# Tail of a two-layer graph kernel: root jobs, norm cells and the second norm of the last but one chunk are re-ordered

### What is the reference?

```python
def _layernorm(x, axis=-1, eps=1e-05):
    m = jnp.mean(x, axis=axis, keepdims=True)
    v = jnp.var(x, axis=axis, keepdims=True)
    return (x - m) / jnp.sqrt(v + eps)

# layer 0: eight Euler steps over the dense adjacency
h = einsum('bnd,ed->bne', x, fc_in_w) + fc_in_b
h = h + dt * (alph * 0.5 * (einsum('nm,bmd->bnd', adj, h) - h) + h @ w_eff - h + x)   # 8 times

# layer 1: attention over 256 edges (src, dst), 4 heads
e = einsum('behd,hd->beh', leaky_relu(Xq[:, src] + Xq[:, dst], 0.2), a) + log(A0[src, dst] + EPS)
attn = segment_softmax(e, src)
Y = segment_sum(attn[..., None] * Xv[:, dst], src) @ W_out.T

x = _layernorm(x + layer0(x, adj))
x = _layernorm(x + layer1(x, adj))
```

### Which lines change?

The norms of the last chunk get cells of their own (`ln_slot`). GpSimd's job shrinks from four operations (variance plus epsilon, negated mean, root, shift) to two (`root`); VectorE makes the shifts that ScalarE needs, and where VectorE normalises itself it subtracts the mean instead (`centre`). GpSimd's four gathers move: two ahead of the first root, one behind it, one behind the four roots. VectorE takes the statistics of the chunk before the last in pieces between its steps of the first norm, the edge gathers and the softmax; ScalarE normalises two tiles of that chunk before and two after the edge values. The waits of GpSimd and VectorE ahead of the last four root jobs go. VectorE's order in the last loop is statistics, shift of the tile before, moments. TensorE gets six more matmuls on dead data ahead of `u_tile`.

```diff
+        def ln_slot(k, cc):
+
+            return 0 if cc == CHUNKS - 1 else k
+
+        def var_count(k, cc):
+
+            return NT * (1 + cc - (CHUNKS - 2) if k else 0)
...
+            def root(k, cc, t, n):
+
+                slot = ln_slot(k, cc)
+                var = moment[:, slot, t:t + n, :, 1]
+                pool.wait_ge(ln_var[k], NT * cc + t + n)
+                pool.tensor_tensor(var, var, eps[:, 0:n, :], ALU.add).then_inc(var_fixed, n)
+                pool.wait_ge(var_fixed, var_count(k, cc) + t + n)
+                pool.tensor_tensor(rstd[:, slot, t:t + n, :], var, nhalf[:, 0:n, :], ALU.pow).then_inc(ln_rstd[k], n)
+
             def tail(cc):
-                rsqrt(0, cc, 0, 1)
-                rsqrt(0, cc, 1, 1)
+                gather_z(cc - 1, range(PAIRS))
+                root(0, cc, 0, 1)
+                gather_z(cc - 1, range(PAIRS, PAIRS + 1))
                 x1_split(cc, 0)
-                rsqrt(0, cc, 2, 1)
-                rsqrt(0, cc, 3, 1)
-                gather_z(cc - 1, range(NT))
-                rsqrt(1, cc - 1, 0, 2)
-                rsqrt(1, cc - 1, 2, 2)
-                pool.wait_ge(ln_done[1], NT * cc)
+                root(0, cc, 1, 1)
+                root(0, cc, 2, 1)
+                root(0, cc, 3, 1)
+                gather_z(cc - 1, range(PAIRS + 1, NT))
+                root(1, cc - 1, 0, 2)
+                root(1, cc - 1, 2, 2)
                 for t in range(NT):
-                    rsqrt(1, cc, t, 1)
+                    root(1, cc, t, 1)
...
             def tail(cc):
-
-                for t in range(NT):
-                    if t in (1, 2):
-                        normalise(0, cc, t, x1)
-                    x1_copy(cc, t, y2h, (0, NT - 1))
+                x1_copy(cc, 0, y2h, (0, NT - 1))
+                normalise(0, cc, 1, x1)
+                x1_copy(cc, 1, y2h, (0, NT - 1))
+                normalise(0, cc, 2, x1)
+                x1_copy(cc, 2, y2h, (0, NT - 1))
+                x1_copy(cc, 3, y2h, (0, NT - 1))
                 for b in range(CB):
                     gather_hi(cc, b, yps[:, b, :], (gh[:, b, :] if b < 2 else kth[:, 0, b - 2, :]))
                 lin(cc, 0, *att)
                 lin(cc, 1, *left)
                 exponential(cc)
+                for t in range(PAIRS):
+                    normalise(1, cc - 1, t, r2)
                 for p in range(2):
                     av_copy(cc, p)
                 for t in range(ET):
                     u_hi(cc, t)
-                for t in range(NT):
+                for t in range(PAIRS, NT):
                     normalise(1, cc - 1, t, r2)
...
                 for i in range(23):
                     pe.matmul(yps[:, 2, :], ident_r[:, :], y2h[:, i % NT, :], start=True, stop=True)
                 attention(cc, yps[:, 1, :], yps[:, 2, :])
+                for i in range(6):
+                    pe.matmul(att[0][:, :], ident_r[:, :], y2h[:, i % NT, :], start=True, stop=True)
                 for t in range(ET):
                     u_tile(cc, t)
...
-            def stats(k, cc, t, rows):
-                for b in range(CB):
-                    ins = dve.bn_stats(st[:, k, t, b, :], rows[:, b * D:(b + 1) * D])
-                ins.then_inc(ln_stats[k], 1)
+            def stats(k, cc, t, rows, batches=range(CB)):
+                slot = ln_slot(k, cc)
+                for b in batches:
+                    ins = dve.bn_stats(st[:, slot, t, b, :], rows[:, b * D:(b + 1) * D])
+                if b == CB - 1:
+                    ins.then_inc(ln_stats[k], 1)
 
             def add_ends(cc):
                 for t in range(ET):
                     dve.wait_ge(ends_landed[t], 32 * (cc + 1))
                     dve.tensor_tensor(both_rows(t), both_rows(t), dst_rows(t), ALU.add).then_inc(ends_added, 1)
 
-            def z_stats(cc, t):
+            def z_stats(cc, t, batches=range(CB)):
                 dve.wait_ge(z_landed[t], 16 * (cc + 1))
-                stats(1, cc, t, r2[:, t, :])
+                stats(1, cc, t, r2[:, t, :], batches)
 
             def moments(k, cc, t, n):
 
                 dve.wait_ge(ln_stats[k], NT * cc + t + n)
                 dve.sem_inc(ln_turn[k], 1)
+                slot = ln_slot(k, cc)
                 for i in range(t, t + n):
                     for b in range(CB):
-                        ins = dve.bn_aggr(moment[:, k, i, b, :], st[:, k, i, b, :])
+                        ins = dve.bn_aggr(moment[:, slot, i, b, :], st[:, slot, i, b, :])
                 ins.then_inc(ln_var[k], n)
+
+            def shifts(k, cc, t, n, needed):
+
+                slot = ln_slot(k, cc)
+                cells = rstd[:, slot, t:t + n, :]
+                dve.wait_ge(ln_rstd[k], NT * cc + t + n)
+                if needed:
+                    dve.scalar_tensor_tensor(out=shift[:, slot, t:t + n, :], in0=moment[:, slot, t:t + n, :, 0], scalar=-1.0,
+                                             in1=cells, op0=ALU.mult, op1=ALU.mult).then_inc(ln_shift[k], n)
+                else:
+                    dve.sem_inc(ln_shift[k], n)
+
+            def centre(k, cc, t, tiles, bank=None):
+
+                slot = ln_slot(k, cc)
+                for b in range(CB):
+                    cols = slice(b * D, (b + 1) * D)
+                    ins = dve.tensor_scalar(tiles[:, t, cols], (tiles[:, t, cols] if bank is None else bank[:, cols]),
+                                            moment[:, slot, t, b, 0:1], rstd[:, slot, t, b:b + 1], ALU.subtract, ALU.mult)
+                ins.then_inc(ln_dve[k], 1)
...
-            def softmax_sum(cc):
+            def softmax_total(cc):
 
                 dve.wait_ge(sm_exp, cc + 1)
                 sm(cc, 5, dve.tensor_tensor_scan(smg[:, :], same[:, :], smf[:, :], 0.0, ALU.mult, ALU.add))
 
                 sm(cc, 6, dve.tensor_tensor_scan(sme[:, ::-1], seg[:, E:0:-1], smg[:, ::-1], LOWEST, ALU.add, ALU.max))
+
+            def softmax_weights(cc):
+
                 sm(cc, 7, dve.reciprocal(smg[:, :], sme[:, :]))
                 dve.tensor_tensor(attn_h[:, :], smf[:, :], smg[:, :], ALU.mult)
                 sm(cc, 8, dve.tensor_tensor(sme[:, :], smf[:, :], smg[:, :], ALU.mult))
                 dve.tensor_tensor(attn_l[:, :], sme[:, :], attn_h[:, :].bitcast(F32), ALU.subtract).then_inc(attn_ready, 1)
+
+            def softmax_sum(cc):
+                softmax_total(cc)
+                softmax_weights(cc)
...
             def tail(cc):
-                for t in range(NT):
-                    out_add(cc, t)
-                    stats(0, cc, t, x1[:, t, :])
-                    moments(0, cc, t, 1)
-                    if t == 1:
-                        normalise(0, cc, 0, x1)
-
+                out_add(cc, 0)
+                stats(0, cc, 0, x1[:, 0, :])
+                moments(0, cc, 0, 1)
+                out_add(cc, 1)
+                shifts(0, cc, 0, 1, False)
+                centre(0, cc, 0, x1)
+                stats(0, cc, 1, x1[:, 1, :])
+                moments(0, cc, 1, 1)
+                out_add(cc, 2)
+                stats(0, cc, 2, x1[:, 2, :])
+                shifts(0, cc, 1, 1, True)
+                moments(0, cc, 2, 1)
+                out_add(cc, 3)
+                stats(0, cc, 3, x1[:, 3, :])
+                shifts(0, cc, 2, 1, True)
+                moments(0, cc, 3, 1)
                 x1_split(cc, 1, y2h, y2l, x1_last)
-                normalise(0, cc, 3, x1)
+                z_stats(cc - 1, 0)
                 x1_split(cc, 2, y2h, y2l, x1_last)
+                shifts(0, cc, 3, 1, False)
+                centre(0, cc, 3, x1)
                 x1_split(cc, 3, y2h, y2l, x1_last)
+                z_stats(cc - 1, 1)
                 for b in range(CB):
                     gather_lo(cc, b, yps[:, b, :], *((gh[:, b, :], gl[:, b, :]) if b < 2 else (kth[:, 0, b - 2, :], ktl[:, 0, b - 2, :])))
+                z_stats(cc - 1, 2, range(2))
                 leaky(cc, 0, att[0])
+                z_stats(cc - 1, 2, range(2, CB))
                 leaky(cc, 1, left[0])
+                moments(1, cc - 1, 0, 2)
                 softmax_max(cc, yps[:, 0, 0:E])
-                softmax_sum(cc)
+                z_stats(cc - 1, 3, range(1))
+                softmax_total(cc)
+                shifts(1, cc - 1, 0, 2, True)
+                softmax_weights(cc)
+                z_stats(cc - 1, 3, range(1, CB))
                 for p in range(2):
                     attend_values(cc, p, yps[:, 1 + p, :], av_ready)
                 for p in range(2):
                     dve.wait_ge(av_hi, 2 * cc + p + 1)
                     dve.tensor_tensor(avl[:, 2 * p:2 * p + 2, :], vv[:, 2 * p:2 * p + 2, :],
                                       avh[:, 2 * p:2 * p + 2, :].bitcast(F32), ALU.subtract).then_inc(av_lo, 1)
-                z_stats(cc - 1, 0)
-                z_stats(cc - 1, 1)
+                moments(1, cc - 1, 2, 2)
                 u_lo(cc, 0)
-                z_stats(cc - 1, 2)
-                moments(1, cc - 1, 0, 2)
```

(13 more changed lines are left out.)

### What did one profiled run look like?

How to read it: one execution, slowest core, us unless ns; L and a number is a source line. 1 busy time by engine, 2 the same in 40 slices (tenths; PEclk the granted TensorE clock), 3 DMA queues, 4 the chain that set the end, 5 groups by cost and what they waited for, 6 DMA issues and landing times.

```text
span 415.8 us, 5443 instructions
## 1 busy us (share of the span) xinstructions
PE 385.1 (93%) x1964; PEld 330.4 (79%) x1964; DVE 256.3 (62%) x727; ACT 144.9 (35%) x313; POOL 121.6 (29%) x159
## 2 busy tenths in 40 slices
PE   4999999999999999899999999999999999988840
PEld 3778899898888998878889989778998888756730
DVE  6878855454674443884674348837744487566863
ACT  3321421521234243222336433223455234054162
POOL 3501030210024400243548000746380002283045
PEclk9999999999999999999999999999999999999985
DMA  8100000300002300603434004344240040106024
GB/s 221 39 2 0 2 0 0 104 0 2 0 25 77 102 2 0 204 0 76 86 105 124 26 19 123 104 99 92 88 129 27 0 123 16 39 9 95 1 76 127
DMA packets 26943, 24.54 MB, mean 59 GB/s; under 512 B 2978, under 2 KB 20260, under 8 KB 26916
## 3 DMA queue, kind: packets, MB, share of 16 engines
q1 hardware_dynamic: 23348, 17.90, 14.0%
q0 software_dynamic: 2752, 6.29, 7.4%
q10 hardware_dynamic: 816, 0.00, 0.1%
HBM read 15.28 MB, written 8.91 MB: 58 GB/s over the span
## 4 chain that ended last, share of the span: by engine, by line
PE 75%; DVE 15%; ACT 4%; POOL 3%; issue 1%; DMA 1%; SPq 0%; DVEq 0%; POOLq 0%; ACTq 0%
PE left L769 21%; PE yps L701 18%; PE left L791 15%; PE att L701 6%; PE yps L734 5%; DVE tv L1244 3%; PE att L757 2%; POOL rstd L401 2%; ACT r L531 2%; PE att L798 1%; PE yps L1019 1%; DVE smg L1311 1%; DVE tv L1238 1%; DVE y L1219 1%; DMA r<-in_adj_dram 1%
## 5 line engine op out<-in xcount | busy, mean ns | idle before, releaser
L701 PE MATMUL yps<-rh,kth 128*128 128x384 f32 x192 | 65.1, 339 | 0.0
L701 PE MATMUL yps<-rh,ktl 128*128 128x384 f32 x192 | 64.3, 335 | 0.0
L701 PE MATMUL yps<-rl,kth 128*128 128x384 f32 x192 | 64.3, 335 | 0.0
L1202 DVE TENSOR_TENSOR ktl<-left,kth 128x512 fp32r<-128x512 f32 x32 | 22.0, 689 | 37.1 <-ACT kth L524 37.0
L1210 DVE TENSOR_TENSOR y2l<-yps,y2h 128x256 fp32r<-128x256 f32 x32 | 13.5, 422 | 50.8 <-ACT y L547 50.7
L387 POOL CAST xh<-xraw 128x512 fp32r<-128x512 f32 x15 | 10.3, 688 | 106.2 <-DMA xraw<-in_x_dram 88.4
L701 PEld LDWEIGHTS yps<-rh,kth 128*128 128x128 f32 x192 | 36.1, 188 | 0.6 <-issue 0.2
L701 PEld LDWEIGHTS yps<-rl,kth 128*128 128x128 f32 x192 | 36.1, 188 | 0.4
L546 ACT ACTIVATE y2h<-yps 128x256 fp32r<-128x256 f32 x32 | 12.3, 384 | 69.2 <-PE yps L701 69.0
L701 PEld LDWEIGHTS yps<-rh,ktl 128*128 128x128 f32 x192 | 36.0, 188 | 0.0
L524 ACT ACTIVATE kth<-left 128x512 fp32r<-128x512 f32 x32 | 19.0, 593 | 37.5 <-PE left L769 37.5
(11 more groups left out here) (297 smaller groups left out, 935.0 us busy)
## 6 DMA issues: line engine op xcount, KB each, us to landing
xraw<-in_x_dram SPq DMA_DIRECT2D x16, 256.0 KB, 4.1
x_rows<-y SPq DMA_DIRECT2D x12, 256.0 KB, 2.1
r<-x_rows SPq DMA_DIRECT2D x3, 1024.0 KB, 7.9
out_dram<-r SPq DMA_DIRECT2D x12, 256.0 KB, 2.3
u_rows_d<-tv SPq DMA_DIRECT2D x6, 256.0 KB, 2.1
r<-in_adj_dram SPq DMA_DIRECT2D x4, 256.0 KB, 4.0
out_dram<-xraw SPq DMA_DIRECT2D x4, 256.0 KB, 2.3
r<-u_rows_d,small POOLq DMA_INDIRECT x12, 5.6
```

Of the source, the lines that this page charges most:

```text
L701: mm = pe.matmul(out_ap, l, r, start=(i == 0), stop=(i == len(todo) - 1))
L1202: dve.tensor_tensor(ktl[:, b % 2, j, :], left[(j - 1) % 2][:, :], kth[:, b % 2, j, :].bitcast(F32), ALU.subtract).then_inc(left_free, 1)
```

### How fast was the old version?

| | |
|---|---|
| time, median of three runs | 419.89 us (419.4 to 422.24) |
| the profiled execution: its time, its span | 417.55 us, 415.8 us |
| busy over the span: PE, DVE, ACT, POOL | 93%, 62%, 35%, 29% |
| stretch 380.60 to 388.70 us: PE, DVE, ACT, POOL busy | 8.07, 6.56, 0.42, 0.00 us |
| stretch 388.70 to 398.60 us | 8.21, 8.14, 2.43, 2.33 us |
| stretch 398.60 to 405.00 us | 1.22, 3.43, 6.26, 2.27 us |
| stretch 405.00 to 415.80 us | 0.00, 4.03, 3.01, 6.32 us |

### What was predicted before the run?

No engine's busy time but a chain across engines was taken to bound the last 55 us. Gains of 6.7 or 5.2 us less 0.6 gave 6.1 or 4.6; 5.7 was taken: 414.2 us, range 411.6 to 416.8.

### What happened to the run time?

Faster: a run takes 1.2% less time than it did.

The median went from 421.06 us (419.4 to 423.06, four runs) to 414.75 us (413.01 to 417.15, four runs); the ratio is 0.988, with a 95% interval of 0.9845 to 0.9914. The changed kernel is faster by 1.2%. On 421.06 us the interval stands for 3.6 to 6.5 us, so the times alone don't fix the gain more closely.

A forecast was written before the change was run, and what follows sets the result against it.

The forecast's parts named there:

- the last roots wait for ScalarE: Tail after the attention: ScalarE's second norm of the last chunk but one, 6.27 us, holds up GpSimd's last four root jobs.
- half clock in the selection: Second set of selection matmuls: first finished bank at about 396.9 us if six extra matmuls hold TensorE's clock, otherwise about 398.4.
- The rhythm of the last roots: Last norm: each further root about 1.9 us after the one ahead, the last about 1.35, as moments wait behind shifts.
- The last normalise: End of the kernel: starts at about 405.0 us with the clock held, 406.5 without; 6.7 or 5.2 us earlier.
- What was given back: Loss up to the attention, from gather issue, pieces of statistics and one shift in the softmax: 0.6 us.
- The second tile's shift in the first norm: First norm: a gather issue of about 1.7 us makes it some 1.5 us later, mostly hidden by TensorE and VectorE.
- The step that missed: GpSimd's root job cut from four operations to two: the prediction listed no gain of its own for it.
- the sum: Whole tail: gain of 6.1 us with TensorE's clock held, 4.6 at half clock; 5.7 was taken.
- The way to slower: Whole kernel: three losses together, 8.5 us against a gain of 6.7, would end at about 421.7 us; chance of slower 0.03.
- the round trips of the first norm: First norm, between VectorE and GpSimd: a possible loss of the full 1.5 us at three tiles.
- a late softmax: Softmax: the pieces of statistics might push it by 1.5 us.
- a clock fallen a stage earlier: TensorE's clock might fall one stage earlier, for 2.5 us more.

### Why was the prediction right, and where it missed?

The main cause of the 1.2%: the last four root jobs start 6.11 us earlier in the tail (41.09 us instead of 47.20), because they wait no longer for the second norm of the chunk before the last. (The tail is the time from VectorE's first addition of the last chunk's output to the end.) Before, GpSimd could begin them only when ScalarE had ended that norm at 404.87 us, long after the matmuls they belong to. With the norm moved forward, they hang on the last selection matmuls, by way of VectorE's statistics and moments. GpSimd's first operation for these roots shows it, before and after (in brackets its idle time and what ended it):

```profile
404.94 0.20 POOL L398 TENSOR_TENSOR moment<-moment,eps 128x4 f32<-128x4 f32 x1 [3.84 <-ACT r L531]
```

```profile
404.69 0.20 POOL L492 TENSOR_TENSOR moment<-moment,eps 128x4 f32<-128x4 f32 x1 [3.83 <-DVE moment L1305]
```

After reached the tail 5.66 us later in its profiled execution, so the second row stands 5.91 us earlier in the tail. The tail shrank from 57.58 to 51.52 us, by 6.06 us. The forecast was 5.7 us, taken off the 419.89 us known then (414.2 us); the median measured is 414.75 us.

**Three waits stood behind one another.** The prediction said that the last roots wait for ScalarE, and that after the change they would hang only on the matmuls. That held, and three kernels, each with more of the change in it, show the layers.
- ScalarE's norm. Giving the last norm its own cells and doing no more took 2.10 us off the tail, although TensorE's clock fell earlier in that run.
- GpSimd's own jobs for the chunk before. With the cells and the six extra matmuls, and nothing moved, the chain that ended last stayed on GpSimd from its first job for the chunk before to the last root, and 3.22 us were gone (54.36 us).
- The first finished bank. Only with the norm, its statistics and the gathers moved forward, and GpSimd's jobs made shorter, did the first last root come at 41.09 us.

Once the norm is moved, own cells are worth 0.56 us: with shared cells and the old wait put back, the tail took 52.08 us. So the move takes nearly all of the wait for ScalarE away by itself. It doesn't carry the whole gain: on top of own cells and the six matmuls it gave 1.18 us while GpSimd kept its four operations (54.36 to 53.18 us), as the attention then came 1.75 us later, and the shorter jobs gave the other 1.66. The move alone was not run. These shares stand on one trace each; the medians of the variants of the changed kernel (413.85 to 414.75 us) don't show them.

**The clock.** The prediction priced TensorE's half clock in the selection at 1.5 us, and left open whether six matmuls would hold it off. They did: the granted clock was 1.00, in this trace and in the four others with these matmuls. Without them it fell to 0.50 and the tail took 1.52 us more. Put into the kernel before by themselves, they held the clock, and the tail stayed where it was (57.60 against 57.58 us), as there VectorE's statistics waited for GpSimd's shift and not for the bank.

**The rhythm of the last roots.** The prediction had 1.9 us from root to root, and about 1.35 for the last. Measured: 1.90, 1.89 and 1.30 us. That is slower than before (1.74 us), though GpSimd does two operations instead of four, because VectorE's moments of the next tile stand behind its shift of this one. With the four operations put back they followed every 1.74 us again. The last normalise was forecast 6.1 us earlier with the clock held, all given back included; it came 6.17 us earlier.

**What was given back.** The forecast was 0.6 us up to the attention. At VectorE's product with the attention weights the changed kernel was 0.39 us late (31.61 against 31.22 us of the tail). The second tile's shift in the first norm was 1.5 us later, as predicted (8.17 against 6.65 us of the tail), and most of it was hidden.

**The step that missed.** GpSimd's shorter job had no term in the sum; before the run that undid it I expected at most 0.8 us for it. With the four operations put back in the changed kernel the tail took 53.18 us, 1.66 us more than 51.52. Most of that is lost in the first norm, 1.45 us by the product with the attention, and not at the last roots: with a gather issue in the same queue, GpSimd's second shift comes so late that TensorE stands 2.53 us (in the changed kernel 1.51) and starts the second tile's edge gather 1.01 us later, and then the clock falls to half in that edge gather. The gather issue stands on the chain there, and in the changed kernel it ends 0.26 us before it would hold anything up; but the gathers were not put back by themselves. The sum took the clock there as held and gave no reason for it. That it did hold in the changed kernel was in part luck.

**The way to slower** would have needed the round trips of the first norm in full, a late softmax and a clock fallen a stage earlier. In the changed kernel the round trip cost 1.5 us at the second tile only (0.4 at the third), and the clock held. Two of the three came in part elsewhere: with four operations put back, the second tile of the first norm was late and the clock fell in its edge gather; with own cells alone the clock fell a stage earlier than before, and the first selection matmul came 2.09 us later, where the prediction had priced 2.5.

### What carries over to other kernels?

When a late wait is taken away, look for the next one behind it: here ScalarE's norm, GpSimd's queue and TensorE's bank stood in one line, so each remedy was worth little or much by what else was in. Old work at the end of a kernel can go into waits further forward, and then separate cells for it matter little (0.56 us here); where it stays, they are worth more (3.24 us with the clock held, 57.60 to 54.36). Count an engine's queue, and not its operations alone: a job shorter by 0.5 us (1.29 instead of 1.79 us) made the last roots follow no faster, and was worth 1.45 us up to the attention, where a gather issue stands in the same queue.

### What did the runs show of the hardware?

Two things were not expected. First, TensorE's clock fell at different places with the same work on TensorE. In the kernel before it was 1.00 for most of the edge sums, which start at 391.57 us after a gap of 1.69 us, and fell at their end:

```profile
393.00:394.00 1.00, 1.00 (x12) 1.00 (x10) 0.87 (x5) 0.60 (x1) 0.00 (x0) 1.00 0.00 0
394.00:395.00 1.00, 1.00 (x6) 0.99 (x5) 1.00 (x5) 0.24 (x1) 0.00 (x0) 0.53 0.00 0
```

With the last norm's own cells put into that kernel and nothing else, TensorE's order unchanged, the edge sums started at 395.71 us after a gap of 1.70 us, and the clock fell at their start (0.95 in the stretch from 395 us, 0.50 from 396 us on). So this stage alone does not set the moment, and what sets it stays open.

Second, a GpSimd addition of 128 x 4 elements, about 0.20 us in the other rows of its line, took 0.71 us in the changed kernel beside a VectorE subtraction with both inputs in SBUF. Its timeline shows both:

```profile
374.59 0.69 DVE L1338 TENSOR_TENSOR y2l<-y,y2h 128x512 fp32r<-128x512 f32 x1
374.64 0.71 POOL L492 TENSOR_TENSOR moment<-moment,eps 128x4 f32<-128x4 f32 x1 [0.72 <-DVE moment L1305]
```

The addition ended 0.07 us behind the subtraction (375.35 and 375.28 us). In the kernel before, the same addition took 0.56 us beside the same subtraction and also ended 0.07 us behind it (369.16 and 369.09 us). The Trainium skill, SBUF — State Buffer, section "Who interferes with whom", says that a VectorE instruction with two SBUF inputs contends with a GpSimd instruction that reads SBUF, and that the ports they share are an exclusive lock; the rows of both kernels agree.
